# Decoder layer: self-attention scores in 32-row array tiles, cross attention with value and output weights multiplied beforehand

### What is the reference?

```python
# self attention: 16 heads of 8, rotary embedding on q and k
q, k, v = proj(Wq, bq), proj(Wk, bk), proj(Wv, bv)
out = softmax((q_rot * 8**-0.5) @ k_rot.T) @ v
x = x + out @ Wo.T + bo                     # q, k, v from layernorm(x)

# cross attention: 8 heads of 64
q = (layernorm(x) @ Wq).reshape(B, Sq, 8, 64).transpose(0, 2, 1, 3)
k = (context @ Wk).reshape(B, -1, 8, 64).transpose(0, 2, 1, 3)
v = (context @ Wv).reshape(B, -1, 8, 64).transpose(0, 2, 1, 3)
attn = softmax(einsum('bhid,bhjd->bhij', q, k) * 64**-0.5)
out = einsum('bhij,bhjd->bhid', attn, v)
x = x + out.transpose(0, 2, 1, 3).reshape(B, Sq, 512) @ Wo + bo

# 8 routed experts (top 2) and 2 shared ones, hidden width 176, on layernorm(x)
x = x + sum_e w[e] * ((silu(x @ gate_e) * (x @ up_e)) @ down_e)
```

### Which lines change?

The self-attention scores take 32 rows of the array for each group of four heads, two groups at a time, straight from the rotated queries `qr`; `qG` is no longer made. Only the keys are still masked, on ScalarE for all four quads (before: quad 0 on ScalarE, quad 1 on VectorE, quads 2 and 3 on GpSimd).
The cross-attention scores take 64 rows for each head, unmasked, with half as many moving columns in each matmul.
For cross attention the value and output weights of each head are multiplied first (`value_outputs`, into `vo16`). `context_values(b)` then multiplies the context of sequence b by that product (`U`), once for each of 16 sequences, and `cross_out` multiplies the probabilities by `U` and sums over the heads in PSUM. `cross_attend`, `cross_project`, `PTx`, `Vx` and `OTx` are gone. The context and `xw_k` are split into float16 parts, and keys and `U` take three float16 matmuls each.
The bias of the self attention's values goes through `wo_sb` once (`output_bias`) and is added to the output's bias row. The loads come in another order, the values' memset moves from GpSimd to VectorE, the self attention's output uses the `MISC` banks, and the loops on TensorE, VectorE and ScalarE are put in a new order.

```diff
@@ TensorE: scores
-            def scores(u):
...
-                    for pp in range(2):
-                        for b2 in range(2):
-                            b = 4 * quad + 2 * pp + b2
+            def scores(v):
+                if v >= 2:
+                    pe.wait_ge(s_sub, 2 * v - 2)
+                quad = v // 2
+                pe.wait_ge(q_rotated, quad + 1)
+                pe.wait_ge(k_masked, quad + 1)
+                for pp in range(2):
+                    for b2 in range(2):
+                        for u in (2 * v, 2 * v + 1):
+                            g, b, q = u % G, 4 * quad + 2 * pp + b2, (2 * pp + b2) * S
+                            r = slice(g * R, (g + 1) * R)
                             ins = mm(sbank(u)[b2 * S:(b2 + 1) * S, pp * HG * S:(pp + 1) * HG * S],
-                                     qG[:, g, b * S:(b + 1) * S], kM[:, b].rearrange("p i t -> p (i t)"),
+                                     qr[r, quad % 2, q:q + S], kM[r, b].rearrange("p i t -> p (i t)"),
                                      start=True, stop=True)
...
-                    for hp in range(HP):
-                        for b2 in range(2):
-                            b = 2 * p + b2
-                            ins = mm(sbank(u)[b2 * S:(b2 + 1) * S, hp * P:(hp + 1) * P],
-                                     qx[:, hp, b * S:(b + 1) * S], kxM[:, hp, b].rearrange("p j t -> p (j t)"),
-                                     start=True, stop=True)
+            def cross_scores(w):
...
+                for pp in range(2):
+                    for hp in range(HP):
+                        for b2 in range(2):
+                            for h2 in range(2):
+                                b = 4 * w + 2 * pp + b2
+                                r, tok = slice(h2 * D2, (h2 + 1) * D2), slice(b * S, (b + 1) * S)
+                                col = (pp * HP + hp) * S
+                                ins = mm(sbank(2 * w + h2)[b2 * S:(b2 + 1) * S, col:col + S], qx[r, hp, tok], kx[r, hp, tok],
+                                         start=True, stop=True)

@@ TensorE: values and output of the cross attention
-            def context_values(p):
-                ps, full = claim(f"cv_{p}")
...
-                mm(ps[:, :], ctxT_sb[:, p * P:(p + 1) * P], xwv_sb[:, :], start=True, stop=True).then_inc(full, 1)
+            def value_outputs():
...
+                for hp in range(HP):
+                    for h2 in range(2):
+                        ps, full = halves[h2]
+                        r = slice(h2 * D2, (h2 + 1) * D2)
+                        ins = mm(ps[0:DC, hp * D:(hp + 1) * D], xwv_sb[r, hp, :], xwo_sb[r, hp, :], start=True, stop=True)
...
+            def context_values(b):
...
+                for n, (c, w) in enumerate(((0, 0), (0, 1), (1, 0))):
+                    for j in range(2):
+                        ins = mm(ps[j * S:(j + 1) * S, :], ctx16[:, c, tok],
+                                 vo16[:, w, j].rearrange("p h a e -> p (h a e)"), start=(n == 0), stop=(n == 2))
...
-            def cross_attend(p):
...
-                for j in range(2):
-                    for b2 in range(2):
-                        for c in range(2):
-                            hp = 2 * j + c
-                            ins = mm(o[c * S:(c + 1) * S, j, :, b2, :], Vx[:, 2 * p + b2, hp, :],
-                                     PTx[:, u % 2, 2 * hp + b2, :, :], start=True, stop=True)
...
-            def cross_project(p):
...
-                for k in range(HP):
-                    ins = mm(ps[:, 0:D], OTx[:, p % 2, k, :], xwo_sb[:, k, :], start=(k == 0), stop=(k == HP - 1))
+            def cross_out(w):
...
+                for pp in range(2):
+                    for h2 in range(2):
+                        for a in range(2):
+                            for b2 in range(2):
+                                ins = mm(ps[b2 * S:(b2 + 1) * S, pp * D:(pp + 1) * D],
+                                         PT[:, (NU1 + 2 * w + h2) % NPT, (2 * pp + a) * P + b2 * S:(2 * pp + a) * P + (b2 + 1) * S],
+                                         U[:, 4 * w + 2 * pp + b2, h2, a, :],
+                                         start=(h2 == 0 and a == 0), stop=(h2 == 1 and a == 1))

@@ TensorE: keys of the context
-                mm(ps[:, :], xwk_sb[:, hp * P:(hp + 1) * P], ctxT_sb[:, hf * HALF:(hf + 1) * HALF],
-                   start=True, stop=True).then_inc(full, 1)
+                mm3(ps[:, :], [xwk16[:, s, hp * P:(hp + 1) * P] for s in range(2)],
+                    [ctx16[:, s, tok] for s in range(2)]).then_inc(full, 1)

@@ ScalarE
-                for j in range(2):
-                    ins = nc.scalar.activation(kxM[:, hp, hf * BPH:(hf + 1) * BPH, j, :], src, ACT.Copy,
-                                               scale=mask_h2[:, j:j + 1])
+                nc.scalar.copy(kx[:, hp, hf * HALF:(hf + 1) * HALF], ps[:, :]).then_inc(free, 1)
...
-                    for j in range(2):
-                        r = slice(j * S, (j + 1) * S)
-                        ins = nc.scalar.copy(PTx[r, u % 2, :, j, :], src[r])
+                nc.scalar.copy(PT[:, u % NPT, :], tbank(u)[:, :]).then_inc(t_copied, 1)
...
-            def copy_otx(p):
...
-                nc.scalar.copy(OTx[:, p % 2, :, :].rearrange("p k s -> p (k s)"), pvb[:, :]).then_inc(pv_copied, 1)
+            def copy_u(b):
...
+                nc.scalar.copy(U[:, b].rearrange("p h a e -> p (h a e)"), ps[:, :]).then_inc(free, 1)

@@ VectorE
-            def mask_q0():
...
-                for g in range(G):
-                    nc.vector.tensor_scalar(qG[:, g, 0:QT], qr[:, 0, :], mask_g[:, g:g + 1], None,
-                                            ALU.mult).then_inc(q0_masked, 1)
-            def mask_k1():
...
+            nc.vector.memset(VM[:], 0.0).then_inc(vm_zeroed, 1)
```

More of the change, by code:

```diff
@@ L34 @@
 G, HG = 4, 4
+R = P // G
 H2, D2 = 8, 64
@@ L311, in inverse_std, with rest_context @@
                                         ALU.pow).then_inc(rstd_ready, 1)
[L313 to L318, removed]
+            def rest_context():
+                pool.wait_ge(ctx_hi, 1)
+                nc.gpsimd.tensor_tensor(xwk16[:, 1, :], xwk_sb[:], xwk16[:, 0, :], ALU.subtract).then_inc(ctx_lo, 1)
+                for hf in range(2):
+                    pool.wait_ge(ctx_hi, hf + 2)
+                    tok = slice(hf * HALF, (hf + 1) * HALF)
+                    nc.gpsimd.tensor_tensor(ctx16[:, 1, tok], ctxT_sb[:, tok], ctx16[:, 0, tok],
+                                            ALU.subtract).then_inc(ctx_lo, 1)
             def mask_k(quad):
@@ L361, in _ @@
             inverse_std(1)
+            rest_context()
             rest([xwq_sb[:, i] for i in range(2)], xwq_raw, 2)
[L363 to L366, removed]
+            nc.gpsimd.memset(wT[:], 0.0).then_inc(wT_zeroed, 1)
+            pool.wait_ge(rows_ready, 1)
             nc.gpsimd.tensor_tensor(xb_sb[:], x_sb[:], rows_sb[:, 0:1, :].broadcast_to([P, NT, D]),
                                     ALU.add).then_inc(xb_ready, 1)
[L369 to L377, removed]
+            for c in range(8):
                 split_chunk(c)
@@ L559, in _ @@
                 if j == 0:
+                    copy_kx(2)
+                    copy_kx(3)
                     copy_xnT(1, 1)
+                    vo_float16(0)
+                    vo_float16(1)
                     copy_v(0)
[L562 to L565, removed]
-                if j == 16:
-                    bias_ot(2)
-                if 2 <= j < NU + 2 and not 16 <= j <= 19:
+                if j == 1:
+                    split_weights(xwq_sb[:, 0], xwq_raw, "xq")
@@ L569, in _ @@
+                if 2 <= j < NU + 2:
                     copy_t(j - 2)
+                if j == 1:
+                    mask_k(1)
+                if j == 2:
+                    copy_u(0)
                 if j == 3:
-                    copy_kx(3)
+                    copy_v(1)
                 if j == 4:
-                    copy_v(1)
-                if j in (9, 12):
-                    copy_cv(j // 3 - 1)
+                    mask_k(2)
+                    copy_u(1)
+                if j == 6:
+                    copy_u(2)
@@ L576, in _ @@
+                if j == 7:
+                    copy_u(3)
+                if j == 8:
+                    copy_u(4)
+                    mask_k(3)
+                if j == 9:
+                    copy_u(5)
+                if j == 10:
+                    copy_u(6)
+                if j == 12:
+                    copy_u(7)
                 if j == 14:
                     copy_xnT(2, 0)
+                    copy_kx(4)
                 if j == 15:
+                    copy_kx(5)
                     copy_xq(0)
-                if j == 16:
-                    copy_kx(5)
@@ L595, in _ @@
+                if j == 18:
+                    copy_xq(1)
+                if j == 19:
+                    copy_u(9)
+                if j == 20:
+                    copy_u(10)
```

(87 more changed lines are left out.)

368 lines of the change are left out of this document (160 added, 208 removed).

### What did one profiled run look like?

The page is one execution under the profiler, slowest core; times in us unless marked ns, Lnnn a source line. Parts: engine busy times, 40 slices in busy tenths (PEclk is TensorE's granted clock), DMA queues, the critical chain, the costliest instruction groups (busy, mean ns, idle before and its releaser), DMA issues.

```text
span 190.1 us, 4163 instructions
## 1 busy us (share of the span) xinstructions
PE 165.1 (87%) x1599; PEld 103.2 (54%) x1599; DVE 134.7 (71%) x279; ACT 115.7 (61%) x227; POOL 81.8 (43%) x78
## 2 busy tenths in 40 slices
PE   7576985999999689849999799997998799999992
PEld 2134543665657346635757687653664566666661
DVE  3468998969989627986184554888787987556642
ACT  2148178795788385658779974653649344555450
POOL 1459560847445000763052440074443455544540
PEclk9999999999999999996999999999999999999997
DMA  5980000031221200100000000000000001000001
GB/s 143 304 280 0 0 2 3 0 84 56 59 58 57 78 0 3 59 14 2 10 0 3 2 3 0 0 5 0 0 3 2 0 3 38 17 0 3 2 3 55
DMA packets 6900, 6.43 MB, mean 34 GB/s; under 512 B 736, under 2 KB 5312, under 8 KB 6880
## 3 DMA queue, kind: packets, MB, share of 16 engines
q1 hardware_dynamic: 6480, 5.63, 10.0%
q10 hardware_dynamic: 400, 0.53, 0.9%
HBM read 5.63 MB, written 0.52 MB: 32 GB/s over the span
## 4 chain that ended last, share of the span: by engine, by line
PE 53%; DVE 16%; ACT 14%; issue 7%; POOL 5%; DMA 3%; POOLq 1%; DVEq 0%; ACTq 0%
PE bank L930 6%; PE bank L1006 6%; PE bank L932 6%; PE bank L931 6%; DVE xn_sb L638 4%; PE bank L1175 4%; PE bank L1037 4%; PE bank L1100 4%; ACT Vx L487 3%; PE bank L1110 3%; DMA x_sb<-x_dram 3%; PE bank L1179 2%; POOL rstd L310 2%; PE bank L1159 2%; ACT ex L460 2%
## 5 line engine op out<-in xcount | busy, mean ns | idle before, releaser
L339 POOL TENSOR_TENSOR qG<-qG 128x512 f16<-128x512 f32 (+1 forms) x26 | 30.1, 1157 | 38.4 <-ACT qG L527 38.3
L520 ACT ACTIVATE qG<-bank 128x512 f32<-128x512 f32 (+1 forms) x28 | 16.7, 597 | 24.4 <-PE bank L932 24.4
L798 DVE TENSOR_TENSOR qG<-bank,qG 128x512 f32<-128x512 f32 (+1 forms) x28 | 19.3, 690 | 13.0 <-PE bank L932 11.5
L695 DVE TENSOR_REDUCE mx<-bank 128x8 f32<-128x512 f32 x24 | 16.3, 680 | 6.1 <-PE bank L1022 4.5
L527 ACT CAST qG<-qG 128x512 f16<-128x512 f32 (+1 forms) x28 | 17.1, 612 | 5.5 <-DVE qG L802 3.5
L460 ACT ACTIVATE ex<-sh 128x512 f32<-128x512 f32 x24 | 15.2, 632 | 6.6 <-DVE sh L698 6.5
L1006 PE MATMUL bank<-kM,qG 128*64 128x256 f32 x128 | 16.9, 390 | 1.3 <-DVE qG L679 1.3
L1175 PEld LDWEIGHTS bank<-wd_sb,qG 128*128 128x128 f16 (+1 forms) x224 | 14.7, 98 | 6.2 <-ACT qG L527 0.7
L698 DVE TENSOR_TENSOR sh<-bank,mx 128x512 f32<-128x512 f32 x24 | 16.6, 692 | 1.6 <-ACT ex L460 0.8
L1175 PE MATMUL bank<-wd_sb,qG 128*128 128x128 f16 (+1 forms) x224 | 17.1, 219 | 0.6 <-ACT qG L527 0.6
L802 DVE TENSOR_TENSOR qG<-bank,qG 128x512 f32<-128x512 f32 x22 | 15.2, 692 | 0.7
(11 more groups left out here) (131 smaller groups left out, 380.7 us busy)
## 6 DMA issues: line engine op xcount, KB each, us to landing
stage<-w_gate_dram SPq DMA_DIRECT2D x3, 256.0 KB, 6.6
stage<-w_up_dram SPq DMA_DIRECT2D x3, 256.0 KB, 2.6
stage<-w_down_dram SPq DMA_DIRECT2D x3, 256.0 KB, 2.9
x_sb<-x_dram SPq DMA_DIRECT2D x2, 256.0 KB, 5.7
out_dram<-x_sb SPq DMA_DIRECT2D x2, 256.0 KB, 2.3
ctxT_sb<-ctxT_dram ACTq DMA_DIRECT2D x1, 384.0 KB, 4.7
sel_sb<-selector_dram SPq DMA_DIRECT2D x1, 352.0 KB, 6.4
qG<-attn_w_dram SPq DMA_DIRECT2D x1, 320.0 KB, 5.9
```

What stands on the lines that cost most here:

```text
L339: nc.gpsimd.tensor_tensor(hs[0:r, u % 2, 1, :], hh[0:r, u % 2, :], hs[0:r, u % 2, 0, :], ALU.subtract).then_inc(h_lo, 1)
L520: nc.scalar.activation(sg[0:r, u % 2, :], gbank(u)[0:r, :], ACT.Silu).then_inc(sg_ready, 1)
L695: link(nc.vector.reduce_max(mx[:, u % 2, :], v, AX.X))
L798: nc.vector.tensor_tensor(dst, ubank(u)[0:r, :], sg[0:r, u % 2, :], ALU.mult).then_inc(hu_ready, 1)
```

### How fast was the old version?

| what | before |
|---|---|
| time, median of 3 runs (lowest to highest) | 191.97 us (191.63 to 193.36) |
| span of the profiled execution, first to last instruction | 190.1 us |
| that execution's own time | not recorded apart from the three runs |
| TensorE matmuls busy | 165.1 us (87%) |
| VectorE busy | 134.7 us (71%) |
| ScalarE busy | 115.7 us (61%) |
| GpSimd busy | 81.8 us (43%) |
| mean granted TensorE clock | 0.986 |
| chain that ended last, by engine | PE 53%, DVE 16%, ACT 14%, issue 7%, POOL 5%, DMA 3% |

### Did it help?

Slower: a run takes 23.2% more time than it did.

| what | before | after |
|---|---|---|
| time, median (lowest to highest) | 192.67 us (191.63 to 194.12), 4 runs | 237.15 us (236.07 to 238.07), 4 runs |
| span of the profiled execution | 190.1 us | 234.5 us (that execution took 236.33 us) |
| mean granted TensorE clock | 0.986 | 0.849 |
| TensorE busy | 165.1 us | 172.1 us |
| VectorE busy | 134.7 us | 134.9 us |

The ratio is 1.232 (95% interval 1.224 to 1.241): slower by 23%, where 180 us was forecast. No engine is near full: TensorE is busy for 73% of the span, where it was 87%. Some executions of a kernel take a few per cent longer than the others, mostly at a lower granted clock; ratios and intervals here are of the faster ones, medians of all.

A forecast was written before the change was run, and what follows sets the result against it. TensorE was taken to bound both attention stretches, with VectorE close behind in the first and ScalarE nearly full in the last; 1.5 + 2.5 + 2 + 6 = 12 us off 192 gave 180 us, 8 times in 10 between 173 and 187.

The forecast's parts named there:

- the sum: Whole kernel: gains of 1.5, 2.5, 2 and 6 us added to 12 us, from 192 to 180 us.
- The gain of 12 us: Ahead of the untouched experts: total saving forecast for start, self attention, layer norms and projections, and cross attention.
- Start, 1.5 us: Start: four VectorE query masks, 2.46 us, leave the chain; splitting the context on ScalarE gives part back; 1.5 us off.
- Self attention, 2.5 us: 33.5 to 56 us: paired score units save TensorE about 5.5 us, but VectorE's work stays, so about 2.5 us off.
- VectorE's floor: First stretch, 33.5 to 56 us: VectorE's 20.0 busy of 22.5 us stay, limiting the self-attention gain.
- the first stretch: 33.5 to 56 us, self attention: TensorE busy without a gap; eleven score units give up about 5.5 us.
- Layer norms and projections between the two attentions, 2 us: From 56 to 92 us: 2 us off for the layer norms and projections.
- Pairs of units cost what one unit did: Self-attention scores: if two row groups run at once, a pair costs TensorE what one unit did, 1.01 us.
- Cross attention, 6 us off the last stretch: 92 to 117.5 us: TensorE falls 6 to 7 us, ScalarE no longer binds; 6 us off.
- the 64 matmuls that came in: Last stretch: some 64 matmuls, 8.9 us, replace the weighted sum's 52 (7.2 us) and output projection's 28 (8.1 us).
- The rival of the prediction: Attentions: row groups run serially, U evictions and key masks on ScalarE delay exponentials; about 194 us; slower by over 1%: 0.05.

### Why was the prediction wrong?

The change was forecast to take 192 us to 180 us and took 237.15 us. The main cause of the loss is the new order of work on the engines, and with it the order in which two shared PSUM banks are handed from call to call; it is not the new arithmetic. With the same calls and the same shared banks in another order, the changed kernel took 185.9 us, 0.963 (0.957 to 0.970) of the kernel before. With both parts of the arithmetic in the old kernel's order it took 191.5 us, 0.990 of it.

**The step that failed first: the sum took the durations of the new instructions and kept the old waits.** It priced what goes and what comes on each engine, and took for granted that each engine still finds its input in time. In the old order it mostly did: up to the experts' first matmul TensorE idled for 17.8 of 119.8 us. In the new one it idled for 55.3 of 164.5 us. The self attention's output had left its private bank for one of two that serve all projections; in VectorE's program the call that gives the bank back stood behind the shifts of up to four more score units (a shift subtracts the maximum); and ScalarE had evictions of U, which wait for such a bank, ahead of exponentials that VectorE waited for. Two small edits bear it out. Moving one rotation and two normalisations earlier on VectorE took the time to 222.5 us, with 9.3 us less idle time on TensorE. Moving seven evictions of U behind the next exponential, with nothing else, took it to 228.1 us; in its profile TensorE idled as long as before (55.0 us), and what fell was the time of its matmuls, by 7.0 us at a higher clock. So the order decides the time, but not through the length of the waits alone.

**The clock was left out.** The changed kernel and its reordered form run the same matmuls, 1219 records of them ahead of the experts. TensorE was busy with them for 109.2 us at a granted clock of 0.79 in the first, and for 86.4 us at 0.97 in the second. The stretch is 53.9 us longer (164.5 - 110.6): 31.0 us of that are more idle time (55.3 against 24.3 us), and 22.9 us are the same matmuls taking longer. (Against a second profile of the reordered kernel, at a clock of 0.89, the two parts are 31.4 and 20.1 us.) In the changed kernel the clock went down to half in nine stretches, all but the last ahead of the experts; the kernel before has two such stretches in all. One of the nine, 61.5 to 78.6 us, began inside the 3.5 us in which TensorE waited for a shared bank. The Trainium skill, "TensorE: Matmul & The Clock Gate", Part 1 on the clock gate, says that "the default state is throttled, and activity releases the throttle"; the trace agrees, 0.70 in the stretch in which TensorE was busy for 33 of 52 us. The sum of the gaps does not settle the clock, though: the two profiles of the reordered kernel idle for 24.3 and 23.9 us and have 0.97 and 0.89. The small tiles are not what lowered it: the reordered kernel has all of them and reached 0.97. Filler matmuls raised it from 0.79 to 0.86, and the time stayed at 236.0 us. Among the four executions of the changed kernel the clock of the whole went from 0.821 to 0.871, and the time only from 237.97 to 236.07 us.

**The gain of 12 us was not there in the old order either.** Its terms, against what was measured:

- Start, 1.5 us: wrong sign with the cross part in. Unit 2's exponential started at 34.7 us in place of 29.5 us, since the product of the weights and the first U stand ahead of it. No term had this. With the unmasked queries alone it started at 28.7 us, so the masks were worth about 0.7 us there; in the reordered changed kernel it started at 25.8 us.
- Self attention, 2.5 us: not seen. From unit 2's to unit 12's exponential it took 25.1 us before and 25.0 us with unmasked queries one unit at a time, where a unit still costs 0.95 us of TensorE. In the reordered changed kernel, whose score time on TensorE is half, it took 26.9 us. TensorE is busy for 24.9 us of these all the same, with products for U among the calls there, and VectorE for 23.0 us. The term took the whole way down to VectorE's floor (20.0 of 22.5 us) and put nothing in the room that the scores left. (It also counted eleven units in the first stretch, where the trace has nine and a half, 76 records and 9.8 us; the floor hid that.) No run has the pairs without the products for U, so what they are worth by themselves stays open.
- Layer norms and projections between the two attentions, 2 us: no run measured this term by itself.
- Pairs of units cost what one unit did: right. A pair took 1.07 us, a single unit before 1.01 us. The Trainium skill, "TensorEngine Tiling (Array Packing)", Key Properties, says that different tiles can run their matmuls in parallel; the trace agrees, 7.8 us for 16 units against 15.2 us when the groups did not follow each other.
- Cross attention, 6 us off the last stretch: right in mechanism and size, but not a gain of the whole. The stretch was 5.4 us shorter with both parts in the old order, and TensorE had 5.5 us less in it; the 64 matmuls that came in took 8.6 us, forecast at 8.9 us. The later start took nearly all of it back. In the reordered kernel the cross attention, from unit 16's exponential to the experts' first matmul, took 39.0 us, where the kernel before took 46.3 us.

**The rival of the prediction was wrong too.** It had row groups run one after the other, which they do not, and evictions of U and key masks on ScalarE hold up the exponentials, for 194 us. The second half is part of what happened, but the loss was 44.5 us in place of 2 us, and it is not the amount of work: ScalarE has less of it than before (103.5 against 115.7 us), and with the same evictions and masks in another place the kernel took 185.9 us.

What stays open: how much of the 22.9 us of slower matmuls lies on the path; which of the many moved calls cost the rest, since single moves were tried for three small groups only; whether the old kernel has a better order than the one tried, which was estimated at 184 us and took 194.9 us; and whether an order exists that beats 185.9 us.

### What carries over to other kernels?

When a change rewrites the order of work of several in-order engines, a sum of durations prices only the work: ask of each shared bank who gives it back and what stands ahead of that call in its engine's program, and of each eviction whether it stands ahead of something that another engine needs sooner. Judge new arithmetic in the old order, and a new order with the old arithmetic, before the two are judged together; here the first was worth 1% (0.990), the two with a fitting order 4% (0.963), and the two with a poor order cost 23%. When TensorE's share falls while its busy time rises, look at the granted clock: the same matmuls may be running slower. So a moved call can bring more than the wait that it ends: moving three calls of VectorE took off 14.6 us, and in the profiles 9.3 us of that was idle time of TensorE and 4.8 us faster matmuls.

### What did the runs show of the hardware?

- Two row groups of 32 rows, each with two column halves of 64, overlap without interleaved issue, as long as they follow each other: 7.8 and 7.9 us for 64 matmuls of 256 float32 columns, where groups that did not follow each other took 15.2 us.
- 112 more float16 matmuls of 512 columns, 31.4 us of TensorE's busy time in 14 places, raised the granted clock of the attention only from 0.79 to 0.86.
- Two executions of the same kernel, with 24.3 and 23.9 us of idle time on TensorE ahead of the experts, had granted clocks of 0.97 and 0.89 there; the same 1219 matmul records kept it busy for 86.4 and 89.2 us.
